# Second attention: three runs of transposes a pair of heads, another order of the units, and queries, values and side work at other places

**Trace summary.** The page is one execution under the profiler, slowest core; times in us unless marked ns, Lnnn a source line. Parts: engine busy times, 40 slices in busy tenths (PEclk is TensorE's granted clock), DMA queues, the critical chain, the costliest instruction groups (busy, mean ns, idle before and its releaser), DMA issues.

```text
span 1546.5 us, 26335 instructions
## 1 busy us (share of the span) xinstructions
PE 1458.9 (94%) x8801; PEld 861.6 (56%) x8801; DVE 1074.9 (70%) x3430; ACT 938.1 (61%) x2448; POOL 738.9 (48%) x1260
## 2 busy tenths in 40 slices
PE   4999999999999999988999999999999999998999
PEld 2433433443337889874565655656565565655566
DVE  5999999998963787446667677676767766673433
ACT  4578877887774333435757667575757667673221
POOL 7433655655545543534636455363635534342322
PEclk9999999999999999999999999999999999999999
DMA  7366555445424565630000000000000000020421
GB/s 140 60 156 146 120 132 138 89 112 144 123 95 167 177 222 186 232 103 12 15 1 13 3 5 12 1 15 1 15 1 8 8 1 2 1 56 0 97 69 55
DMA packets 70600, 113.39 MB, mean 73 GB/s; under 512 B 18857, under 2 KB 35114, under 8 KB 70458
## 3 DMA queue, kind: packets, MB, share of 16 engines
q0 software_dynamic: 33104, 61.73, 16.3%
q1 hardware_dynamic: 36928, 49.19, 10.6%
q10 hardware_dynamic: 434, 0.79, 0.2%
HBM read 71.86 MB, written 39.91 MB: 72 GB/s over the span
## 4 chain that ended last, share of the span: by engine, by line
PE 61%; DVE 23%; ACT 9%; issue 3%; POOL 2%; another core or an unknown queue 1%; DMA 1%; ACTq 0%; POOLq 0%; DVEq 0%
DVE mx L1753 8%; PE bank L1366 6%; ACT ar L1593 6%; PE pS L1333 5%; PE bank L1346 5%; PE bank L1177 4%; PE pS L1148 4%; PE bank L1375 4%; PE pS L1252 3%; PE bank L1266 3%; PE pS L1253 3%; PE bank L1303 3%; PE bank L1318 3%; PE bank L1414 3%; PE bank L1168 2%
## 5 line engine op out<-in xcount | busy, mean ns | idle before, releaser
L2435 POOL TENSOR_SCALAR ar<-ar,rd 128x512 f32<-128x512 f32 (+3 forms) x512 | 263.9, 535 | 294.1 <-DVE rd L2168 289.1
L1593 ACT ACTIVATE ar<-ar,nm 128x512 f32<-128x512 f32 (+3 forms) x512 | 284.9, 558 | 166.2 <-DVE nm L2159 165.9
L1753 DVE TENSOR_REDUCE mx<-pS 128x1 f32<-128x512 f32 x512 | 322.4, 682 | 30.7 <-PE pS L1148 25.5
L2159 DVE CUSTOM_DVE_ANT_0 ar<-pS,maskf 128x512 f32<-128x512 f32 (+3 forms) x512 | 228.4, 484 | 17.8 <-PE pS L1333 15.9
L1503 ACT ACTIVATE ar<-bank 128x512 f32<-128x512 f32 x342 | 196.3, 599 | 53.4 <-PE bank L1168 46.4
L1148 PE MATMUL pS<-all_r 64*128 64x512 f32 x512 | 213.6, 486 | 6.6 <-DVE mx L1753 4.5
L1346 PE MATMUL bank<-identr,all_r 128*128 128x128 f32 x1280 | 200.4, 286 | 15.2 <-ACT ar L1603 7.6
L1346 PEld LDWEIGHTS bank<-identr,all_r 128*128 128x128 f32 x1280 | 132.8, 141 | 115.7 <-issue 78.8
L1148 PEld LDWEIGHTS pS<-all_r 64*128 64x128 f32 x512 | 90.2, 192 | 150.7 <-DVE mx L1753 140.6
L1333 PE MATMUL pS<-ar 64*128 64x512 f32 (+3 forms) x1024 | 173.0, 456 | 0.0
L1366 PE MATMUL bank<-ar 128*64 128x512 f32 (+3 forms) x1024 | 152.7, 440 | 0.6 <-ACT ar L1603 0.6
(11 more groups left out here) (304 smaller groups left out, 2634.8 us busy)
## 6 DMA issues: line engine op xcount, KB each, us to landing
rows_in<-zrow SPq DMA_DIRECT2D x16, 1024.0 KB, 5.2
ar<-gd SPq DMA_DIRECT2D x16, 512.0 KB, 6.6
all_r<-dk POOLq DMA_DIRECT2D x56, 128.0 KB, 3.8
dk<-xT SPq DMA_DIRECT2D x21, 256.0 KB, 3.3
dq<-xT SPq DMA_DIRECT2D x16, 256.0 KB, 4.2
rows_out<-ar SPq DMA_DIRECT2D x32, 128.0 KB
all_r<-dq POOLq DMA_DIRECT2D x28, 144.0 KB, 3.9
all_r<-dq POOLq DMA_DIRECT2D x28, 128.0 KB, 3.4
```

The source lines that it names most:

```text
L1593: S.activation(p, p, ACT.Exp, bias=nm1[:, c:c + 1], scale=-1.0, accum_out=den1[:, c:c + 1]).then_inc(*s_e1.inc(u, a))
L1753: V.tensor_reduce(mx[Gr % 2][:, col:col + 1], bS[n % 3], AX.X, ALU.max, negate=True).then_inc(*s_mx.inc(Gr, c))
L2159: V.tensor_tensor_reduce(pr_[pi][:, 0:w], pS[u % 2][:, 512 * a:512 * a + w], maskf[:, 512 - w:512], -0.125, 3e38, ALU.add, ALU.min, accum_ ...
L2435: G.tensor_scalar(p, p, rd1[:, c + a:c + a + 1], 1.0, ALU.mult, ALU.mult).then_inc(*s_p1.inc(u, a))
```

**Timings so far.**

| | before |
|---|---|
| median of 3 runs | 1550.85 us |
| lowest | 1550.44 us |
| profiled execution | 1548.06 us, span 1546.5 us |
| TensorE matmul (PE) busy | 1458.9 us (94%) |
| VectorE (DVE) busy | 1074.9 us (70%) |
| ScalarE (ACT) busy | 938.1 us (61%) |
| GpSimd (POOL) busy | 738.9 us (48%) |

**Reference program.**

```python
def _L1_attn_ref(x, W_K, W_Q, W_V, W_O):
    K = jnp.einsum('bpd,ihd->biph', x, W_K)
    Q = jnp.einsum('bpd,ihd->biph', x, W_Q)
    V = jnp.einsum('bpd,ihd->biph', x, W_V)
    scores = jnp.einsum('biph,biqh->biqp', K, Q)
    scores = jnp.where(mask[None, None, :, :], scores, NEG_INF)   # lower triangle
    attn = jax.nn.softmax(scores / np.sqrt(d_head), axis=-1)
    z = jnp.einsum('biph,biqp->biqh', V, attn)
    z_flat = jnp.transpose(z, (0, 2, 1, 3)).reshape(b, q_len, -1)
    return jnp.einsum('bqf,df->bqd', z_flat, W_O)
```

**Modification.** The units of a pair go in the order 4, 2, 3, 1 blocks. The transposes of the last two units (3 and 1 blocks) share one bank: they stand one right behind the other, the last one from column 384, and are copied once both are done. In the even rounds this one run stands ahead of both head projections, and the copy of the queries stands ahead of the maxima of the second unit. In the odd rounds the values stand ahead of the first unit's transposes, and ScalarE's copy of the product (`take_z`) is a unit of its own at the end of the round. Side work moves to other rounds, and most of `v1` to odd ones.

```diff
-UNITS = [(b, r, qb) for b in range(NB) for r in range(8) for qb in (3, 0, 2, 1)]
+UNITS = [(b, r, qb) for b in range(NB) for r in range(8) for qb in (3, 1, 2, 0)]
...
-        if k == 7 and b > 0:
+        if k == 8 and b > 0:
             add("rturn1", b - 1)
-        if k == 9 and b > 0:
+        if k == 10 and b > 0:
             add("logits", "d", b - 1)
-        if k == 11 and b > 1:
+        if k == 12 and b > 1:
             add("gturn", b - 2)
...
-    V1_AT = (6, 8, 10, 12, 13, 14, 15, 16)
+    V1_AT = (7, 9, 11, 13, 14, 15, 16, 17)
...
-            r = 8 * b + k // 2 + 1
-            if k % 2 == 0 and r < 8 * NB:
-                add("heads", r // 8, r % 8, 0)
-        if old:
-            add("turnp", p, 0)
-            add("turnp", p, 1)
-        if now:
-            add("exp1", u, 1)
-            add("soft", u + 1)
-            if k % 2 == 0 and r < 8 * NB:
-                add("heads", r // 8, r % 8, 1)
-            add("exp1", u + 1, 0)
-            add("exp1", u + 1, 1)
-            add("norm", u)
-            add("norm", u + 1)
-        if x % 2 and 0 <= z < NU // 4:
-            for kb in range(4):
-                add("values", z, kb)
+        r = 8 * b + k // 2 + 1
+        if k % 2 == 0:
+            if old:
+                for a in range(2):
+                    add("turnp", p, a)
+                    add("turnp", p + 1, a)
+            if now:
+                add("exp1", u, 1)
+                for a in range(2):
+                    if r < 8 * NB:
+                        add("heads", r // 8, r % 8, a)
+                add("soft", u + 1)
+                add("exp1", u + 1, 0)
+                add("exp1", u + 1, 1)
+                add("norm", u)
+                add("norm", u + 1)
+        else:
+            if now:
+                add("exp1", u, 1)
+                add("soft", u + 1)
+            if 0 <= z < NU // 4:
+                for kb in range(4):
+                    add("values", z, kb)
+            if now:
+                add("norm", u)
+            if old:
+                add("turnp", p, 0)
+                add("turnp", p, 1)
+            if now:
+                add("exp1", u + 1, 0)
+                add("exp1", u + 1, 1)
+                add("norm", u + 1)
+            if 0 <= z < NU // 4:
+                add("take_z", z)
...
-        if old:
+        if old and k % 2:
             add("turnp", p + 1, 0)
             add("turnp", p + 1, 1)
...
+    def turned_at(u):
+
+        return 384 if u % 4 == 3 else 0
...
-                PE.wait_ge(*(s_td if a else s_ta).at(u - 1, a))
+
+                PE.wait_ge(*(s_td if a else s_ta).at(u - 2 if u % 4 == 3 else u - 1, a))
...
-                at_ = 128 * (qb - t if a else t)
+                at_ = 128 * (qb - t if a else t) + turned_at(u)
...
-            ACTE.wait_ge(*s_t1.at(u, 0))
+            ACTE.wait_ge(*s_t1.at(u + 1 if u % 4 == 2 else u, 0))
...
-        def values(pair, kb):
-            if kb < 3:
-                return
+        def take_z(pair):
 
             ACTE.wait_ge(*s_v.at(pair, 3))
             S.copy(zT[:, pair % 8, :], bank[2][:, :]).then_inc(*s_z.inc(pair, 3))
...
-            DVE.wait_ge(*s_t1.at(u, 1))
+            DVE.wait_ge(*s_t1.at(u + 1 if u % 4 == 2 else u, 1))
```

More of the change, by code:

```diff
@@ L1599, in turnp @@
             qb, i, w = UNITS[u][2], (u // 4) % 2, 128 * (UNITS[u][2] + 1)
-            ACTE.wait_ge(*s_t1.at(u, 0))
+            ACTE.wait_ge(*s_t1.at(u + 1 if u % 4 == 2 else u, 0))
             o = pT[i][:, 128 * qb:128 * qb + 512 * (qb + 1)].rearrange("p (t n) -> p t n", n=512)
             S.copy(o[:, :, 0:128],
-                   tbank[0][:, 0:w].rearrange("p (t n) -> p t n", n=128)).then_inc(*s_ta.inc(u, 0))
-        def values(pair, kb):
-            if kb < 3:
-                return
+                   tbank[0][:, turned_at(u):turned_at(u) + w].rearrange("p (t n) -> p t n", n=128)).then_inc(*s_ta.inc(u, 0))
+        def take_z(pair):
             ACTE.wait_ge(*s_v.at(pair, 3))
@@ L1632, in scalar_program @@
                 "xturn": xturn, "hidden": hidden, "outward": outward, "turn1": turn1, "v1": v1_, "heads": heads, "warm": warm_,
-                "exp1": exp1, "turnp": turnp, "values": values, "rturn1": rturn1, "gturn": gturn,
+                "exp1": exp1, "turnp": turnp, "take_z": take_z, "rturn1": rturn1, "gturn": gturn,
                 "gate": gate}
@@ L2173, in turnp @@
             qb, i, w = UNITS[u][2], (u // 4) % 2, 128 * (UNITS[u][2] + 1)
-            DVE.wait_ge(*s_t1.at(u, 1))
+            DVE.wait_ge(*s_t1.at(u + 1 if u % 4 == 2 else u, 1))
             V.tensor_copy(pT4[i][:, 3 - qb:4, w:w + 128],
-                          tbank[1][:, 0:w].rearrange("p (t n) -> p t n", n=128)).then_inc(*s_td.inc(u, 1))
+                          tbank[1][:, turned_at(u):turned_at(u) + w].rearrange("p (t n) -> p t n", n=128)).then_inc(*s_td.inc(u, 1))
         def op1(b):
```

**Predicted.** The prediction took TensorE to bound the second attention. From 1550.85 us it took 10 for the removed run and 3 for recovered idle time, and added 3 for the late exp: 1540.9, given as 1541 us, range 1529 to 1557.

**Outcome.** The kernel now needs 0.91% more time.

The changed kernel takes 1565.93 us (median of 10 runs; the kernel before 1551.0 us in the same number). The ratio is 1.0091, with a 95% interval of 1.0068 to 1.0114: slower by 0.9%, some 14 us. The forecast was 1541 us, faster by 10.

What follows compares the result with a forecast made beforehand.

Steps and rivals of the forecast that it cites:

- TensorE bounds the stage, so only its own stream pays: Second attention: TensorE's matmuls are busy 195.57 us in a 200 us stretch, so only its stream or its standstills pay.
- A run's start and end cost 0.1 to 0.2 us, so one run fewer saves 10 us: Second attention's transposes: one of four runs a pair goes; 0.15 us over 64 pairs saves about 10 us.
- The earlier query copy and the spread side work recover 3 us: Second attention's TensorE idle time, 19 us over some 850: earlier query copy and spread side work win back 3 us.
- The odd round's late exp costs 3 us where no side work covers it: Odd rounds: values ahead of the run of 8 delay its ScalarE copy and the last unit's exp, costing 3 us.
- The strongest way to the other side: Every pair: last unit's exp and scaling miss the joined run by 0.35 us; 22 us less 10 gained, kernel 1563 us.

**Why the prediction was wrong.**

The main cause of the slowdown is that the change puts the joined run of eight transposes ahead of the projection of the queries, and with it VectorE's copies of these transposes ahead of its copy of the queries. With the projection and its copy alone put back ahead, and everything else as changed, the kernel took 1.0005 of the time before (0.9991 to 1.002) instead of 1.0091. With values and side work as in the kernel before, the same edit brought 1.0101 down to 1.0013, so the loss doesn't hang on these two. TensorE's own work is not longer by it: run and projections together take 2.60 us in the changed kernel and 2.63 with the queries first. The price is the late copy. VectorE starts it some 3.3 us after the round's scores start (755.68 against 752.42); in the kernel before it was 2.4 (751.80 against 749.43), and with the queries first 2.6 (754.48 against 751.89). What uses the same bank next, value rows, the output projection or router work, waits for it: with values and side work as before, value rows took 1.05 us in the chain instead of 0.86. Even rounds that have such work lost 0.16 to 0.45 us each by it, and even rounds without it nothing.

Point by point:

- **TensorE bounds the stage, so only its own stream pays.** This held. Every gain and loss was found in that stream, as its work or its waits.
- **A run's start and end cost 0.1 to 0.2 us, so one run fewer saves 10 us.** This step failed. The prediction took the cost from runs of different length behind different neighbours, and from the transposes' pieces alone. Behind a projection, runs of 4 and 6 take 0.29 and 0.47 us; behind scores or values, runs of 4 and 8 take 0.47 and 0.81. A further transpose costs 0.085 to 0.09 us ((0.81 - 0.47) / 4, or (0.47 - 0.29) / 2), so a run costs 0.13 us of its own behind scores and less than nothing behind a projection. And what the transposes pay at one place the projections get back: they take 1.05 + 0.93 us where the run stands between them, and 0.93 + 0.86 behind it. In rounds without side work and without a wait, a pair of heads took 8.72 us with four runs and 8.74 with three. With values and side work as before and the queries first, so that only the joined run, the order of the units and the late copy of the product were left of the change, the time was 1.0013 of before (0.9997 to 1.0029). The saving was 0, not 10 us.
- **The earlier query copy and the spread side work recover 3 us.** Wrong in sign for the first, which was no earlier copy at all: in the kernel before, the copy already stood ahead of the second unit's maxima, and ahead of the copy of the transposes as well. The change moved it down in VectorE's list, behind the copies of the joined run, and its matmul down in TensorE's. This put at a gain what became the main loss. The side work does recover time: put back alone, it made the changed kernel slower, 1.0172 of before instead of 1.0091. The idle time that the term was taken from was counted over 850 us; between the first and the last round's scores the second attention has 700.
- **The odd round's late exp costs 3 us where no side work covers it.** The place was right and the mechanism not: it is not the exp of the last unit but the bank. The values had stood between two runs of transposes in one bank and had hidden ScalarE's copy between them; with them moved, the fourth round of the last sequence took 5.40 us, with them put back 4.65. The term was too small as well: the fourth round alone grew from 4.69 to 5.39 us in the middle sequences, which over eight sequences I estimate at 5 to 6 us. Putting the values back gained nothing in all (1.0117 of before), because the scaling of the four-block unit, late behind the queries' copy, then came into the open.
- **The strongest way to the other side** was put at 1563 us, close to what came, by the joined run missing the last unit's scaling in every pair. The trace shows no such wait as the cause: between 860 and 1320 us TensorE's transposes waited for the scaling 5 times, 2.1 us in all, and their weight loads 3.7 us, where before these had waited 21.6. The time agrees by chance.

The Trainium skill, "TensorE: Matmul & The Clock Gate", section "Architectural detail: the array is 16× 32×32, not 1× 128×128", says that TensorE's queue can pull weight loads ahead of matmuls still in flight. No run here shows that reordering; that a run behind a long projection starts without the 0.13 us that it pays behind scores would fit it, and isn't proof of it.

The same page of the Trainium skill, section "Back-to-back issue gap", gives about 81 ns for each of a stream of 128-column matmuls with a weight load each; the runs here give 85 ns a transpose, so by that rule too the number of transposes counts and not the number of runs.

What stays open: of the 14.0 us by which the profiled spans differ, 5.3 lie outside the stretch from the first to the last round's scores, in work that is nearly all unchanged, with a lower granted clock in the trace after. The kernel with the queries first has the same delays there (its second attention begins at 692.1 us) and is level with the kernel before, and over all kernels, with the same work ahead of it, that start lies anywhere from 689.8 to 697.5 us. So they are not a cost of the change that could be told from the spread of the runs.

Nor is it shown what the moved values and side work are worth once the queries come first. In the middle sequences that kernel takes 88.38 us, with values and side work put back 88.84, and the kernel before 88.88. In the last sequence, which has no value rows to stand between the runs, it takes 82.0 us to the start of the last round, where the other two take 78.7 and 77.5. A kernel with the queries first, the side work moved and only the values put back was not run.

**What to carry to other kernels.**

Before you join two runs of a kind to save their starts, read from the chain of waits what a run costs behind each neighbour; a run that starts behind a long matmul may cost nothing. When a piece of TensorE's order is moved, follow its product through the copy, the bank that it frees and the next user of that bank: here the matmuls' own time stayed the same (2.60 against 2.63 us), and the later copy made the difference between 1.0005 and 1.0091 of the time before. Read from the list or the trace of the kernel before where a copy stands now, before you count a new place as earlier. Price a move by whole rounds, as the pieces of one kind shift with their neighbours. A group that stands between two users of one bank is cover for the copy between them, and has to be replaced if it is taken away.

**What the runs showed of the hardware.**

- A transpose of 128x128 costs about 0.085 us in a run. The start of the run costs 0.13 us behind scores or values, and -0.05 us behind a projection (4 in 0.29 us, 8 in 0.63 to 0.65), as the chain's ends are modelled. The projection itself takes 1.05 us behind scores, 0.93 behind transposes and 0.86 behind another projection, so splitting transposes in between two projections costs 0.02 us in all (0.07 - 0.05).
- The modelled busy time of the transposes fell from 200.4 to 160.7 us, the chain's pieces for them rose from 1.77 to 2.09 us a pair, those of the two projections fell from 1.98 to 1.79, and the pair as a whole stayed at 8.72 and 8.74 us: neither the busy time of a kind nor its pieces of the chain are its price.
